# Reordering the last half-block of a fused transformer kernel: output layer, P times W, key products, and the final reads

### What does this kernel compute?

```python
x = x + _L0_attn_ref(xn, ...) + _L0_ffn_ref(xn, ...)
xn = _layernorm(x, axis=-1)
x = x + _L1_attn_ref(xn, ...) + _L1_ffn_ref(xn, ...)
...
def step(state, inp):                       # _L1_attn_ref, once for each token
    qt, kt, vt, at, bt, ot = inp
    old = jnp.einsum('bhvk,bhk->bhv', state, kt)
    erase = jnp.einsum('bhv,bhk->bhvk', old, kt)
    write = jnp.einsum('bhv,bhk->bhvk', vt, kt)
    state = a4 * (state - b4 * erase) + b4 * write
    read = jnp.einsum('bhvk,bhk->bhv', state, qt)
    read = _rmsnorm(read).reshape(B, D)
    out = ot * (read @ W_out + b_out) * ramp
    return (state, out)
...
h = jax.nn.gelu(jnp.einsum('bsd,hd->bsh', x, bw1) + b1, approximate=False)   # _L1_ffn_ref
out = jnp.einsum('bsh,dh->bsd', h, bw2) + b2
```

### Which lines change?

The output layer's tiles 2 and 3 go from behind `b_ab(1, 1)` to the steps of the first half's state chain, and its residual is added in one piece. The first 8 of the 16 products of P times W go ahead of the second half's state chain, into PSUM bank 6 and 7 instead of 2 and 3, and the later steps move up. W of the second half is copied by VectorE instead of ScalarE. The small key products of the second half are issued in two groups with half of W between them. GpSimd's gates wait for `al`, and the key sums go through PSUM. At the end tile 3's root and turn stand ahead of the first part's output product.

```diff
@@ constants and semaphores
-            "residual": ["acca_ready", "acc_ready"],
-            "output_layer": ["ffna_out", "ffn_out"],
...
         def PW_bank(s):
-            return 2
+            return 6
@@ GpSimd
             def last_gates(s):
                 g.wait_ge(S("sg_ready"), count("sg_ready", s))
+                g.wait_ge(S("al_ready"), count("al_ready", s))
@@ ScalarE, after_attention
                 l_spread((1,))
-                b_w(1)
                 spread(1, Px[:, :, :], Pc_of(1), "Px_ready", "Pc_ready")
...
                 b_read_squares(1)
+                b_read(1)
                 b_turned(0)
-                b_read(1)
                 b_turned(1)
@@ TensorE
             def b_ffn_out(s, g):
-                wait(1, "h3_ready" if g < 2 else "Pc_ready")
+                wait(1, "h3_ready")
...
-            def f_kk(s, heads, x=0):
+            def f_kk(s, heads, x=0, tiles=range(CH)):
...
-                    wait_small(s, "qT_ready", "acca_ready")
+                    wait_small(s, "qT_ready", "acc_ready")
...
-                for g in range(CH):
+                for g in tiles:
...
-                ins.then_inc(S("kk_done"), 1)
+                if tiles[-1] == CH - 1:
+                    ins.then_inc(S("kk_done"), 1)
...
             def b_ms(s, g, blocks=range(NB)):
-                wait_small(s, "MoT_ready", "acc_ready")
+                wait_small(s, "MoT_ready", "Ov_ready")
@@ TensorE, after_attention
-                b_w(0, 0)
+                b_w(0, 0, (0,))
                 f_gam(1)
                 f_keys(1, (1,))
-                f_kk(1, range(H1))
+                f_kk(1, range(H1), 0, (0, 1))
+                b_w(0, 0, (1,))
+                f_kk(1, range(H1), 0, (2, 3))
...
                 b_state(0, 10)
+                b_ffn_out(1, 2)
                 b_state(0, 11)
+                b_ffn_out(1, 3)
                 b_y(1, (0,))
...
                 b_ab(1, 1)
-                b_ffn_out(1, 2)
-                b_ffn_out(1, 3)
+                b_pw(1, range(GH // 2))
                 for n in range(CH * NB - 1):
                     b_state(1, n)
-                    if n < GH // 2:
-                        b_pw(1, (2 * n, 2 * n + 1))
-                    if n == 9:
+                    if n < GH // 4:
+                        b_pw(1, (GH // 2 + 2 * n, GH // 2 + 2 * n + 1))
+                    if n == 6:
                         b_mo(1)
+                    if n == 8:
+                        b_ms(1, 0)
                     if n == 10:
-                        b_ms(1, 0)
-                    if n == 11:
                         b_ms(1, 1)
...
-                for part in range(len(READS)):
-                    b_turn_out(part)
-                    b_out(part)
+                b_turn_out(0)
+                b_turn_out(1)
+                b_out(0)
+                b_out(1)
@@ VectorE
-            def b_residual(s, p, x):
+            def b_residual(s, p):
...
-                v.tensor_reduce(ss[:, 1, :], sq[:, 1, :, :].rearrange("p g (h e) -> p (g h) e", e=E1), AX.X, ALU.add).then_inc(S("ss_raw"), 1)
+                sums = bank(keys_bank(1, 1))[:, 0:GH] if s else ss[:, 1, :]
+                v.tensor_reduce(sums, sq[:, 1, :, :].rearrange("p g (h e) -> p (g h) e", e=E1), AX.X, ALU.add).then_inc(S("ss_raw"), 1)
                 wait(s, "ss_raw")
-                v.tensor_scalar(ss[:, 1, :], ss[:, 1, :], 1e-12, None, ALU.max).then_inc(S("ss_ready"), 1)
+                v.tensor_scalar(ss[:, 1, :], sums, 1e-12, None, ALU.max).then_inc(S("ss_ready"), 1)
@@ VectorE, after the attention
             f_sums(1)
-            b_w(0, (0,))
             f_norm(1)
-            b_w(0, (1,))
+            b_w(0, (0, 1))
             f_kk(1, 1)
...
             b_state(0, (11,))
-            b_residual(1, 1, 0)
+            b_residual(1, 1)
...
             f_gam_t(1)
+            b_w(1, (0,))
             l_query_kk()
+            b_w(1, (1,))
             b_maps(1, 1)
-            b_state(1, (0, 1, 2))
-            b_residual(1, 1, 1)
-            b_state(1, (3, 4))
             b_pw(1, 1, (0,))
-            b_state(1, (5, 6, 7))
+            b_state(1, (0, 1, 2, 3, 4))
             b_pw(1, 1, (1,))
-            b_state(1, (8, 9, 10, 11, 12))
+            b_state(1, (5, 6, 7, 8, 9, 10, 11, 12))
```

More of the change, by code:

```diff
@@ L64, in build @@
             "Pc_ready", "Px_ready", "gam_t_ready", "qT_ready", "qn_turned", "Ov_ready", "Mo_turned", "MoT_ready",
-            "ffna_out", "ffn_out", "acca_ready", "acc_ready", "acc2_ready", "bias_ready", "gated_bias",
+            "ffn_out", "acc_ready", "acc2_ready", "bias_ready", "gated_bias",
         }
@@ L900, in l_spread @@
                     ins.then_inc(S(f"Tx{c}_spread"), 1)
[L903 to L907, removed]
             def b_mo(s):
@@ L1307, in b_ffn_out @@
                                     start=(t == 0), stop=(t == FT - 1))
-                if g % 2:
-                    ins.then_inc(S("ffn_out" if g == CH - 1 else "ffna_out"), 1)
+                if g == CH - 1:
+                    ins.then_inc(S("ffn_out"), 1)
             def f_keys(s, those=(1, 0)):
@@ L1925, in f_tokens @@
                     v.tensor_copy(tok[:, i, :, :].rearrange("p g d -> p (g d)"), bank(token_bank(s, i))).then_inc(S(f"tok{i}_copied"), 1)
-            def b_residual(s, p, x):
[L1929 to L1932, removed]
+            def b_residual(s, p):
+                wait(s, "ffn_out")
+                v.tensor_tensor(acc[:, p, :, :], XS[:, s, :, :], bank(ffn_bank(s)).rearrange("p (g d) -> p g d", g=CH), ALU.add).then_inc(S("acc_ready"), 1)
             def refine(y, x, t, names, s, last):
```

### What did one profiled run look like?

One profiled execution on the slowest core, in us unless ns is written; L12 is line 12 of the kernel. 1 busy time (PEld: TensorE's weight loads), 2 busy tenths in 40 slices (PEclk: granted clock), 3 DMA queues, 4 the chain that ended last, 5 costly groups with the idle time before them and its releaser, 6 DMA issues.

```text
span 306.6 us, 6579 instructions; the slowest of 8 cores (299.0 to 306.6 us)
## 1 busy us (share of the span) xinstructions
PE 257.0 (84%) x2597; PEld 181.0 (59%) x2597; DVE 194.3 (63%) x453; ACT 142.6 (47%) x327; POOL 64.9 (21%) x69
## 2 busy tenths in 40 slices
PE   0499779899888899998999999977984989798864
PEld 0245446465455575675677766666782455698843
DVE  3615666865753575779764689998383788553444
ACT  1223643546454465567455344466152078536231
POOL 1300130001694000756130000040043000620600
PEclk9999989999999999999999999998998699699985
DMA  4855000000000000000000000000000000000001
GB/s 105 191 74 174 0 3 0 0 2 2 0 0 2 0 4 0 2 0 2 0 3 2 3 2 1 2 0 2 0 0 2 4 1 0 2 0 4 3 2 34
DMA packets 9550, 4.84 MB, mean 16 GB/s; under 512 B 5168, under 2 KB 9136, under 8 KB 9520
## 3 DMA queue, kind: packets, MB, share of 16 engines
q1 hardware_dynamic: 9520, 4.42, 6.3%
HBM read 4.15 MB, written 0.26 MB: 14 GB/s over the span
## 4 chain that ended last, share of the span: by engine, by line
PE 59%; DVE 24%; ACT 9%; issue 5%; DMA 1%; POOL 0%; SPq 0%; ACTq 0%; DVEq 0%
PE ps_all L1603 9%; PE ps_all L1623 8%; PE ps_all L1350 8%; PE ps_all L1586 7%; PE ps_all L1184 6%; DVE terms L2124 3%; DVE nb L2221 3%; PE ps_all L1237 3%; DVE Tt L2128 2%; ACT PT L1039 2%; PE ps_all L1654 2%; ACT Pbuf L1048 2%; PE ps_all L1426 2%; PE ps_all L1136 2%; PE ps_all L1610 2%
## 5 line engine op out<-in xcount | busy, mean ns | idle before, releaser
L2221 DVE TENSOR_REDUCE nb<-ps_all 128x1 f32<-128x128 f32 (+7 forms) x64 | 45.3, 750 | 21.5 <-PE ps_all L1610 21.3
L1039 ACT ACTIVATE PT<-ps_all 128x384 f32<-128x384 f32 (+3 forms) x48 | 21.9, 489 | 57.1 <-PE ps_all L1586 57.1
L1048 ACT ACTIVATE Pbuf<-ps_all,nb 128x128 f32<-128x128 f32 (+7 forms) x64 | 46.9, 743 | 1.8 <-DVE nb L2221 1.7
L1623 PE MATMUL ps_all<-PT,V 128*64 128x128 f32 x576 | 38.5, 277 | 10.7 <-ACT PT L1039 10.4
L1586 PE MATMUL ps_all<-ident,Pbuf 128*128 128x128 f32 x288 | 43.9, 279 | 2.8 <-ACT Pbuf L1048 1.4
L1623 PEld LDWEIGHTS ps_all<-PT,V 128*64 128x64 f32 x576 | 31.4, 136 | 18.4 <-issue 17.4
L2106 DVE COPY PT<-ps_all 128x384 f32<-128x384 f32 (+3 forms) x48 | 25.2, 552 | 24.5 <-PE ps_all L1586 24.1
L1603 PE MATMUL ps_all<-K,Qp 64*128 64x512 f32 (+3 forms) x192 | 40.2, 523 | 0.1
L1586 PEld LDWEIGHTS ps_all<-ident,Pbuf 128*128 128x128 f32 x288 | 31.1, 140 | 8.8 <-issue 4.8
L1603 PEld LDWEIGHTS ps_all<-K,Qp 64*128 64x128 f32 x192 | 16.1, 188 | 14.6 <-issue 13.6
L1426 PEld LDWEIGHTS ps_all<-St,Qp 128*128 128x128 f32 x62 | 9.9, 193 | 8.3 <-DVE St L2053 5.7
(11 more groups left out here) (260 smaller groups left out, 455.6 us busy)
## 6 DMA issues: line engine op xcount, KB each, us to landing
taps<-taps_dram SPq DMA_DIRECT2D x1, 768.0 KB, 4.9
X<-in_L_attn_tokens_dram SPq DMA_DIRECT2D x2, 256.0 KB, 3.6
hT<-in_L_ffn_w_dram SPq DMA_DIRECT2D x2, 256.0 KB, 5.8
kqT<-in_L_attn_wv_dram SPq DMA_DIRECT2D x1, 256.0 KB, 4.9
wq_sb<-in_L_attn_wq_dram SPq DMA_DIRECT2D x1, 256.0 KB, 4.8
wk_sb<-in_L_attn_wk_dram SPq DMA_DIRECT2D x1, 256.0 KB, 6.0
wo_sb<-in_L_attn_wo_dram SPq DMA_DIRECT2D x1, 256.0 KB, 6.3
Tt<-unit_dram SPq DMA_DIRECT2D x1, 256.0 KB, 10.3
```

The source lines that it names most:

```text
L1039: act.activation(turned_weights(p, 1)[:, first * P:last * P], turn_bank(part)[:, 0:(last - first) * P], ACT.Copy).then_inc(S("PTb_copied"), 1)
L1048: act.activation(weights_of(p, hh)[:, 0:W], heads_banks(p, hh)[:, 0:W], ACT.Exp, bias=nb[:, u:u + 1], accum_out=rs[:, u:u + 1]).then_inc(S ...
L1623: ins = pe.matmul(bank(5)[64 * hh:64 * hh + 64, pair * P:(pair + 1) * P], V[:, j, (2 * pair + hh) * E:(2 * pair + hh + 1) * E], turned_wei ...
L2221: v.tensor_reduce(nb[:, u:u + 1], heads_banks(p, hh)[:, 0:W], AX.X, ALU.max, negate=True).then_inc(S("max_ready"), 1)
```

### How fast was the old version?

| | |
|---|---|
| time, median of 3 runs | 312.85 us (309.89 to 326.4) |
| profiled execution | 308.34 us, span 306.6 us |
| spans of the 8 cores | 299.0 to 306.6 us |
| PE busy | 257.0 us (84%) |
| DVE busy | 194.3 us (63%) |
| ACT busy | 142.6 us (47%) |
| POOL busy | 64.9 us (21%) |
| chain that ended last | PE 59%, DVE 24%, ACT 9%, issue 5% |

### What did the forecast say?

The change was taken to act in the last fifth, where the chain runs through VectorE and waiting matmuls. Its four terms together took about 3 us, or 1%, from 308 to 312.85 us: 307.5 us, range 304 to 311.5.

### What happened to the run time?

The kernel after took 306.27 us as the median of 20 runs (304.15 to 308.42), the kernel before 308.68 us as the median of 20 runs taken beside them. The profiled execution of after took 307.41 us, its slowest core 305.6 us.

What follows compares the result with a forecast made beforehand.

Steps and rivals of the forecast that it cites:

- Key products: Small key products split around half of W: 0.5 to 1 us gained, slowest core; without the gap, 1.2 us later.
- Output layer in the wait: Two output-layer tiles, 2 us of matmul, fill TensorE's idle before Y and should keep the clock: 1.2 us gained.
- P times W ahead of the chain: Half of P times W before the state chain: steps hardly shorten, but Mo's and the first reads' stalls go: 0.9 us.
- End: Reordered tail of the kernel: 0.2 us gained, because VectorE's products end it either way.

### Why was the prediction right about the time and wrong about the chain?

The forecast was 307.5 us and 1% faster; measured were 306.27 us and 0.5% faster (ratio 0.995, 0.9927 to 0.9973). The main cause of the outcome is that the slow cores went, not that the path became shorter on every core. In the profile before, two of the 8 cores ran the first 16 products of Y (which join the inverses of the second half) at a granted clock of 0.50 and needed 21.8 and 22.0 us from there to the second state chain; six ran them at 1.00 and needed 19.1 us. After, all 8 ran them at 1.00 and needed 19.1 us. Over the runs, core spans of 304 us or more fell from 99 of 296 to 18 of 160, while the mean span fell by only 0.8 us (302.6 to 301.8). That the output layer's two tiles do this by keeping TensorE's clock is shown by leaving them out of the kernel after: the granted clock over these products was 0.50 to 0.75, and all 8 cores were late (20.5 to 22.0 us).

That the time lay only 1.2 us from the forecast is in part luck. About 3 us were taken off a time of 308 to 312.85 us, while the kernel before took 308.68 us in the runs beside the result, so a level that was too high and a gain that was too large made up for each other. Of the four priced steps one brought the gain; the key products and the chain lost time on the typical core.

**Key products: forecast 0.5 to 1 us gained for the slowest core.** The step was to issue the small key products in two groups with half of W between them. The parts were seen rightly: keys came 0.61 us sooner, the gap in the products (TensorE waiting for nothing that the profile shows) shrank from 2.2 to 2.5 us to 0.2 to 0.8 us, and the tap products behind them fell from 3.63 to 1.96 us. But the price for a core without the gap was too small: the prediction let its products end 1.2 us later, though its own terms, 1.9 us of W less half a us, give 1.4, and they ended 2.0 us later, since they went from 1.28 to about 3.9 us. The map products behind the taps got gaps of 0.4 to 1.0 us of their own. From the first token turn to the first state chain the median core went from 17.3 to 18.6 us; the three cores with the gap had needed 19.5 to 20.4 us. For the typical core, then, the sign was wrong: with the products put back into one group, and everything else kept, the mean core was 1.1 us faster in the profile and 1.2 us over the runs (300.6 against 301.8 us). For the kernel's time it stays open: that kernel took 0.9876 of the time before (0.9811 to 0.994), an interval that overlaps that of after, and the medians are alike (306.12 and 306.27 us). The prediction counted the gain on the one profiled core, where the gap happened.

**Output layer in the wait: forecast 1.2 us.** Two tiles of the output layer were to fill TensorE's idle ahead of Y and keep its clock. The mechanism was right, the size too small and the reach too wide. On a slow core the first 16 products of Y went from 3.60 to 1.94 us, and the way to the second chain shortened by 2.7 us; on the other six it was 19.1 us before and after. The prediction did not see what the tiles did in their old place, ahead of the second state chain: with this move alone TensorE idled for 2.93 us there and ran the chain at a granted clock of 0.50 (17.2 in place of 11.2 us on seven of 8 cores), and the kernel was slower than before (1.0064, 1.0021 to 1.0107). The forecast names P times W as taking the place that the tiles leave, but gives it no price for the clock; with these two moves together, and the rest as before, the chain took 10.6 to 11.3 us.

**P times W ahead of the chain: forecast 0.9 us.** Half of the products of P times W were to go ahead of the chain, so that Mo, which the reads multiply with the states, comes earlier. This step failed. Both stalls named, 0.35 us for Mo and 0.51 us ahead of the first reads, did go. But the prediction took it that a step hardly depends on the products beside it. They kept the clock: without them the granted clock fell to 0.50 between 5.5 and 7.2 us into the chain (before, at 9.8 to 10.3 us, near the chain's end, on six cores, and not at all on two), a step took 0.92 us in place of 0.69, and the chain went from 11.16 to 11.48 us on the mean core. (With the key products in one group the same chain took 11.04 us, so the loss is 0.3 us at most; the forecast gain is absent either way.) With added, useless products in those steps of after that have no reads, the clock stayed at 1.00, the chain took 10.29 us on every core, and the kernel 0.9869 of the time before (0.9813 to 0.9926). The 0.9 us were there to be had (11.16 to 10.29), but only with the steps filled.

**End: forecast 0.2 us.** Nothing came of it: from the last state to the last addition 7.57 us before, 7.67 after. The last output product did end sooner, 6.4 us behind the last state's addition in place of 6.9, but VectorE's work does not, as these rows of all engines on the slowest core of after show (start, us, engine, line, operation, operands, count, idle before and its releaser):

```profile
300.23 1.92 PE L1451 MATMUL ps_all<-w_out,rdT 128*128 128x128 f32 x8
301.75 0.56 DVE L2082 TENSOR_TENSOR rdn<-ps_all,ogr 128x384 f32<-128x384 f32 x1 [1.85 <-PE ps_all L1451]
302.35 0.56 DVE L2086 TENSOR_TENSOR res<-acc,rdn 128x384 f32<-128x384 f32 x1
302.82 0.28 DVE L2082 TENSOR_TENSOR rdn<-ps_all,ogr 128x128 f32<-128x128 f32 x1
303.14 0.29 DVE L2086 TENSOR_TENSOR res<-acc,rdn 128x128 f32<-128x128 f32 x1
```

The 8 output products of both parts now run as one piece, but they begin later, 4.5 us behind that addition in place of 3.9, and VectorE's four operations wait for the first part and end the kernel one behind the other. The reason given in the prediction, that VectorE ends it either way, was right; the 0.2 us were not.

The Trainium skill, page "TensorE: Matmul & The Clock Gate", section "What's actually happening", says that the throttled clock is the default and that activity releases it, not that a boost is granted. The traces agree: in the second state chain the granted clock fell from 1.00 to 0.50 (2.4 to 1.2 GHz) on all 8 cores of the kernel after, and with the added products it stayed at 1.00 on all 8. One row does not fit as simply: with the output layer moved alone, TensorE was busy for 10.68 of 10.70 us of the chain by the profile, and the clock stayed at 0.50.

What stays open: why some cores have the slow Y and the gap in the key products and others not, in the same program, was not tried. Nor do the times alone rank the kernel after against three of its variants, whose intervals overlap with its own: the kernel before with only the output layer and P times W moved (0.9972, 0.9929 to 1.0015), the kernel after without the two output tiles (0.9962, 0.9932 to 0.9993), and the kernel after with the key products in one group (0.9876, 0.9811 to 0.994).

### What carries over to other kernels?

Before work is moved out of a wait, ask what it does for TensorE's clock there: a wait that costs nothing by itself can become the half-clock entry of a serial chain, and one place filled is another emptied. The chain of small products here, which runs hand in hand with VectorE, was fastest with full-size products in the steps that had room (10.29 us) and slower with them in every step (11.90 us). Where the time is that of the slowest of several cores, compare the cores, over several runs, before pricing a gap, since a repair that every core pays for and few need can lose on the median what it saves on the worst.

### What did the runs show of the hardware?

**A gap at the same place of the instruction list.** In the four profiled kernels that keep the key products in one group, 14 of 32 cores stop after the 112th of the 128 matmuls, mostly for 2.2 to 2.5 us (1.1 to 2.8). A packet of the instruction queue tells the cores apart: on all 14 it moves between 0.4 us before and 1.5 us after the first key product, and the gap ends 2.3 to 2.7 us after it (on the slowest core of before it moves near 234.2 us, and the gap ends at 236.96); on the 18 cores without the gap it moves 1.5 us or more ahead of the first key product, and the next one not before 1.8 us after it. With half of W put between two groups, as in the kernel after, it moves 0.8 to 1.5 us after the first key product on all 8 cores, and they stop for 0.2 to 0.8 us after the 47th of the second group, which is the 111th in all. That ties the gap to the delivery of instructions, of which the key products use up 256 (128 weight loads, 128 matmuls) in 1.28 us; why the packet comes late on some cores is open, and no run moved it.

The Trainium skill, page "Runtime: NRT & Kernel Launch", section "Instruction fetch mechanics", has instructions refilled in blocks of 256 and the crossing of a block mostly hidden. Here the gap of 2.51 us on the slowest core of the kernel before was not.

**VectorE held by GpSimd.** In before, `al`, a small operation of VectorE for the gates, took 0.91 us and ended within 0.05 us of GpSimd's product beside it (228.61 and 228.58 us). After, with GpSimd waiting for it, it took 0.17 us; but `rt`, the next operation with two inputs in SBUF, then took 0.82 us, until GpSimd's next product ended. The timeline of all engines on the slowest core of after:

```profile
230.61 0.17 DVE L1891 TENSOR_SCALAR al<-sg 128x16 f32<-128x16 f32 x1
...
230.93 1.05 POOL L548 TENSOR_TENSOR gam_b<-sg,masks 128x512 f32<-128x512 f32 x1 [3.44 <-DVE al L1891]
231.48 0.17 DVE L1946 TENSOR_SCALAR ss<-ps_all 128x16 f32<-128x16 f32 x1
...
231.94 1.05 POOL L548 TENSOR_TENSOR laG<-la_wide,masks 128x512 f32<-128x512 f32 x1
...
232.19 0.82 DVE L1931 TENSOR_TENSOR rt<-rn 128x16 f32<-128x16 f32 x1 [0.53 <-ACT rn L782]
```

The clamp of the key sums (`ss`), which reads PSUM now, ran in 0.17 us beside GpSimd, where it had taken 0.78 us. The wait was passed on to `rt`, so the changes to gates and sums together moved the keys by 0.61 us and no more.
